# Query and key in two fp16 parts, and the two score products of a slot in different halves of the array's rows

**Profile.** How to read it: one execution, slowest core, us unless ns; L and a number is a source line. 1 busy time by engine, 2 the same in 40 slices (tenths; PEclk the granted TensorE clock), 3 DMA queues, 4 the chain that set the end, 5 groups by cost and what they waited for, 6 DMA issues and landing times.

```text
span 560.1 us, 8503 instructions
## 1 busy us (share of the span) xinstructions
PE 516.2 (92%) x2976; PEld 265.7 (47%) x2976; DVE 393.2 (70%) x798; ACT 307.2 (55%) x537; POOL 190.7 (34%) x182
## 2 busy tenths in 40 slices
PE   5388799889999999997999999989999999999996
PEld 2235244334444434443344245538644854585476
DVE  1689988798998979985997937892375147514743
ACT  0632697568885688864866955650264036403630
POOL 6138642546244472211101022450236024503430
PEclk9779899999999999998998999999999999999999
DMA  5997090701518006184030045230025003400310
GB/s 179 112 120 240 13 103 19 96 4 27 59 30 114 2 3 84 31 107 137 3 129 2 1 143 104 75 86 12 8 88 151 1 20 88 139 1 31 106 43 29
DMA packets 32123, 38.36 MB, mean 68 GB/s; under 512 B 5201, under 2 KB 24625, under 8 KB 32081
## 3 DMA queue, kind: packets, MB, share of 16 engines
q1 hardware_dynamic: 32080, 37.82, 33.5%
HBM read 22.86 MB, written 2.16 MB: 45 GB/s over the span
## 4 chain that ended last, share of the span: by engine, by line
PE 66%; DVE 19%; DMA 6%; issue 3%; SPq 2%; ACT 2%; POOL 1%; ACTq 0%; DVEq 0%
PE bank L682 21%; PE bank L772 13%; DVE mx L1173 7%; PE bank L713 7%; PE bank L697 7%; PE bank L731 6%; PE bank L563 2%; DMA linear<-wgT 2%; DVE rden L1048 2%; SPq L471 2%; PE bank L558 2%; PE bank L645 2%; DMA stack<-work 1%; DMA cw_dram<-feat_q 1%; DVE c_tok L1074 1%
## 5 line engine op out<-in xcount | busy, mean ns | idle before, releaser
L1173 DVE TENSOR_REDUCE mx<-bank 128x1 f32<-128x512 f32 x256 | 162.4, 680 | 28.2 <-PE bank L713 27.9
L841 ACT ACTIVATE probs_w<-bank 128x512 f32<-128x512 f32 x256 | 143.9, 599 | 52.2 <-PE bank L731 51.6
L682 PE MATMUL bank<-xT_sb,work 128*128 128x512 f16 (+1 forms) x672 | 147.0, 379 | 1.2 <-DVE v_sb L1122 1.2
L958 POOL TENSOR_TENSOR stack<-v_sb,stack 128x512 f16<-128x512 f32 (+1 forms) x56 | 68.7, 1233 | 141.5 <-ACT stack L833 141.5
L713 PE MATMUL bank<-stack 96*128 96x512 bf16 x256 | 99.7, 403 | 17.6 <-DMA stack<-work 10.7
L682 PEld LDWEIGHTS bank<-xT_sb,work 128*128 128x128 f16 (+1 forms) x672 | 66.6, 100 | 78.3 <-DVE v_sb L1122 1.7
L731 PE MATMUL bank<-stack 99*128 99x512 bf16 x256 | 97.2, 392 | 6.5 <-ACT probs_w L841 5.8
L817 ACT ACTIVATE v_sb<-bank 128x512 f32<-128x512 f32 (+1 forms) x56 | 33.2, 594 | 93.3 <-PE bank L682 93.2
L772 PE MATMUL bank<-probs_w,stack 128*128 128x256 f16 (+1 forms) x672 | 74.1, 273 | 1.6 <-DVE probs_w L1220 1.6
L772 PEld LDWEIGHTS bank<-probs_w,stack 128*128 128x128 f16 (+1 forms) x672 | 65.4, 97 | 10.6 <-DVE probs_w L1220 2.1
L697 PE MATMUL bank<-probs_w,v_sb 128*32 128x512 f32 x512 | 69.1, 612 | 0.6 <-ACT probs_w L841 0.4
(11 more groups left out here) (131 smaller groups left out, 569.9 us busy)
## 6 DMA issues: line engine op xcount, KB each, us to landing
stack<-work SPq DMA_DIRECT2D x96, 128.0 KB, 5.5
xT_sb<-xT SPq DMA_DIRECT2D x4, 512.0 KB, 7.1
x_sb<-x SPq DMA_DIRECT2D x1, 2048.0 KB, 16.7
mem_tok<-cw_dram SPq DMA_DIRECT2D x8, 256.0 KB, 3.4
v_sb<-cw_dram SPq DMA_DIRECT2D x8, 256.0 KB, 3.3
linear<-wgT SPq DMA_DIRECT2D x1, 1760.0 KB, 12.6
linear<-wuT SPq DMA_DIRECT2D x1, 1760.0 KB, 6.9
linear<-wdT SPq DMA_DIRECT2D x1, 1664.0 KB, 7.3
```

The lines of the kernel that those rows point to most:

```text
L682: ins = nc.tensor.matmul(dst[0:R, :], w[:, jw, c, f * P:f * P + R], xpair[b][:, jx, c, :], start=(c == 0 and p == 0), stop=(c == HC - 1 an ...
L841: nc.scalar.activation(probs[:, n % 8, :], banks[score_bank(n)][:, :], ACT.Exp, scale=SCALE)\
L958: nc.gpsimd.tensor_tensor(hid[0:R, n % HRING, 1, :], hfull[n % 2][0:R, :], hid[0:R, n % HRING, 0, :], ALU.subtract).then_inc(hid_low, 1)
L1173: nc.vector.tensor_reduce(mx[:, i % 2, h * TILES + t:h * TILES + t + 1], banks[max_bank(n)][:, :], AX_X, ALU.max)\
```

**Old kernel.**

- time, median of 3: 559.66 us (558.37 to 559.83)
- span of the profiled execution: 560.1 us
- TensorE busy: 516.2 us (92%)
- VectorE busy: 393.2 us (70%), of which the maxima 162.4 us (256 of 680 ns)
- ScalarE busy: 307.2 us (55%), of which the exponentials 143.9 us
- GpSimd busy: 190.7 us (34%)
- first maximum product, first score product: at 30.1 and 59.4 us
- last maximum product, last score product: at 303.1 and 323.1 us
- stacking transfers: 96 of 128 KB, 5.5 us each from issue to landing (median)

**Computes.**

```
q = x @ Wq.T; k = x @ Wk.T; v = x @ Wv.T          # x (4, 512, 256)
q = q*cos + rotate_half(q)*sin; k likewise        # then heads (4, 16, 512, 16)
mem_out = (qf @ (kf.T @ v)) / (qf . sum(kf)),     qf = elu(q) + 1, kf = elu(k) + 1
attn = softmax(q @ k.T / 4) @ v
combined = (g*mem_out + (1 - g)*attn) @ Wo.T,     g = sigmoid(gate)
x = layernorm(x + combined)
x = layernorm(x + sum_e cw_e * (silu(x@wg_e.T) * (x@wu_e.T)) @ wd_e.T + shared(x))
```

**Change tried.** Query and key are split in two fp16 parts (the second is the rest of the first), so three pairs of parts are stacked: 48 rows in place of 96. The negative maximum is divided by 256 and split in two fp16 parts, and its rows in the key's stack hold 256. Even heads of a group are stacked from partition 0, odd heads from partition 64; the host orders the features so that each transfer moves 64 partitions of the source into 16 of the stack. The lag between the two products grows from 32 to 33 slots, so that the maximum product and the score product of one slot belong to heads of different parity, and the timetable's entries that hang on the lag move with it. ScalarE's second split, GpSimd's third and two of its four operations on the maxima are gone. The stages "split2" and "split3" leave the timetables and "resid" becomes "low"; these tables, the renamed waits and semaphores are left out of the diff below.

```diff
-Q_PARTS = (0, 0, 0, 1, 1, 2)
-K_PARTS = (0, 1, 2, 0, 1, 0)
-KS = len(Q_PARTS) * D
+ROW_GROUPS = 2
+Q_ROWS = ((0, 1), (2,))
+K_ROWS = ((0, 2), (1,))
+KS = 3 * D
+MAX_PARTS = 2
+MAX_SCALE = 256.0
 RING = 6
-LAG = 32
+LAG = 33
...
-STACK_INC = 16 * 2 * len(Q_PARTS)
+STACK_INC = 16 * 2 * 3 * ROW_GROUPS
+PAIR = HG // ROW_GROUPS
...
+        put(i, LAG + u - 32, name, r)
...
-        put(i, u, "expert", n)
+        put(i, LAG + u - 32, "expert", n)
...
+def max_column(h, t):
+
+    return (h % ROW_GROUPS * PAIR + h // ROW_GROUPS) * TILES + t
...
-        part = [[work[:, 4096 + 512 * (3 * t + j):4608 + 512 * (3 * t + j)].bitcast(BF16)
-                 .rearrange("p (c t) -> p c t", c=HC) for j in range(3)] for t in range(2)]
+        part = [[work[:, 4096 + 512 * (2 * t + j):4608 + 512 * (2 * t + j)].bitcast(F16)
+                 .rearrange("p (c t) -> p c t", c=HC) for j in range(2)] for t in range(2)]
...
-        stack = sb("stack", [P, 2 * RING * HG * S], BF16)
-        qk = stack[:, :].rearrange("p (w r h t) -> p w r h t", r=RING, w=2, h=HG)
-        hid = stack[:, :].bitcast(F16).rearrange("p (n j t) -> p n j t", j=2, t=S)
+        stack = sb("stack", [P, 2 * RING * HG * S], F16)
+        qk = stack[:, 0:2 * RING * PAIR * S].rearrange("p (w r h t) -> p w r h t", r=RING, w=2, h=PAIR)
...
-        mres = sb("mres", [UNITS, P])
-        mpart = [sb(f"mpart{j}", [UNITS, 2, P], BF16) for j in range(3)]
+        mpart = sb("mpart", [UNITS, 2, MAX_PARTS, P], F16)
...
-        def first_rest(eng, nc_eng, of, b):
+        def low_part(eng, nc_eng, of, b):
 
             w, cs, done = split_step(of, b)
             eng.wait_ge(split1[w], done)
-            if w == 1:
-                eng.wait_ge(split3[0], done)
-            elif b > 0:
-                eng.wait_ge(split3[1], done - HC)
-            nc_eng.tensor_tensor(resid[:, cs, :], rot[w][:, cs, :], part[w][0][:, cs, :], ALU.subtract)\
-                .then_inc(resid_ready[w], cs.stop - cs.start)
-
-        def third_part(eng, nc_eng, of, b):
-
-            w, cs, done = split_step(of, b)
-            eng.wait_ge(split2[w], done)
-            nc_eng.tensor_tensor(part[w][2][:, cs, :], resid[:, cs, :], part[w][1][:, cs, :], ALU.subtract)\
-                .then_inc(split3[w], cs.stop - cs.start)
+            nc_eng.tensor_tensor(part[w][1][:, cs, :], rot[w][:, cs, :], part[w][0][:, cs, :], ALU.subtract)\
+                .then_inc(low[w], cs.stop - cs.start)
...
+                if pair == 0:
+                    sp.wait_ge(ones_ready, 2)
                 r = 2 * (pair % PAIRS)
-                for w, parts in ((0, Q_PARTS), (1, K_PARTS)):
-                    for n, j in sorted(enumerate(parts), key=lambda x: x[1]):
-                        sp.wait_ge((split1, split2, split3)[j][w], HC * b + c + 1)
-                        sp.dma_start(qk[n * D:(n + 1) * D, w, r:r + 2, :, :], part[w][j][:, c, :])\
-                            .then_inc(stacked[pair % PAIRS], 16)
+                for j, made in enumerate((split1, low)):
+                    for w, rows in enumerate((Q_ROWS, K_ROWS)):
+                        sp.wait_ge(made[w], HC * b + c + 1)
+                        for g in range(ROW_GROUPS):
+                            for n in rows[j]:
+                                sp.dma_start(qk[64 * g + n * D:64 * g + (n + 1) * D, w, r:r + 2, :, :],
+                                             part[w][j][64 * g:64 * g + 64, c, :]).then_inc(stacked[pair % PAIRS], 16)
...
-                for j in range(3):
-                    sp.dma_start(qk[KS + j:KS + j + 1, 0, G % RING, :, :], mpart[j][:, G % 2, :])\
-                        .then_inc(maxed[G % 2], 16)
+                for g in range(ROW_GROUPS):
+                    for j in range(MAX_PARTS):
+                        sp.dma_start(qk[64 * g + KS + j:64 * g + KS + j + 1, 0, G % RING, :, :],
+                                     mpart[8 * g:8 * g + 8, G % 2, j, :]).then_inc(maxed[G % 2], 16)
...
-                    nc.tensor.matmul(banks[max_bank(n)][:, :], qk[0:KS, 0, i % RING, h, t * P:(t + 1) * P],
-                                     qk[0:KS, 1, i % RING, h, :], start=True, stop=True).then_inc(max_ready, 1)
+                    r0 = 64 * (h % ROW_GROUPS)
+                    nc.tensor.matmul(banks[max_bank(n)][:, :], qk[r0:r0 + KS, 0, i % RING, h // ROW_GROUPS, t * P:(t + 1) * P],
+                                     qk[r0:r0 + KS, 1, i % RING, h // ROW_GROUPS, :], start=True, stop=True).then_inc(max_ready, 1)
...
-                        pe.wait_ge(maxed[j % 2], 48 * (j // 2 + 1))
-                        if j == 0:
-                            pe.wait_ge(ones_ready, 1)
+                        pe.wait_ge(maxed[j % 2], 16 * ROW_GROUPS * MAX_PARTS * (j // 2 + 1))
...
-                    nc.tensor.matmul(banks[bank][:, :], qk[0:KS + 3, 1, j % RING, h, t * P:(t + 1) * P],
-                                     qk[0:KS + 3, 0, j % RING, h, :], start=True, stop=True).then_inc(score_ready, 1)
+                    r0, r1 = 64 * (h % ROW_GROUPS), 64 * (h % ROW_GROUPS) + KS + MAX_PARTS
+                    nc.tensor.matmul(banks[bank][:, :], qk[r0:r1, 1, j % RING, h // ROW_GROUPS, t * P:(t + 1) * P],
+                                     qk[r0:r1, 0, j % RING, h // ROW_GROUPS, :], start=True, stop=True).then_inc(score_ready, 1)
...
-                        if kind == "split2":
-                            act.wait_ge(resid_ready[w], done)
-                            nc.scalar.activation(part[w][1][:, cs, :], resid[:, cs, :], ACT.Copy).then_inc(split2[w], cs.stop - cs.start)
...
-            ones2 = float(np.frombuffer(np.array([0x3F80, 0x3F80], np.uint16).tobytes(), np.float32)[0])
-            ones_rows = stack[KS:KS + 3, RING * HG * S:].bitcast(F32)
-            nc.gpsimd.memset(ones_rows, ones2).then_inc(ones_ready, 1)
-            pool.wait_ge(ones_ready, 1)
+            scale2 = float(np.frombuffer(np.array([MAX_SCALE, MAX_SCALE], np.float16).tobytes(), np.float32)[0])
+            for g in range(ROW_GROUPS):
+                scale_rows = stack[64 * g + 32:64 * g + 64, RING * PAIR * S:2 * RING * PAIR * S].bitcast(F32)
+                nc.gpsimd.memset(scale_rows, scale2).then_inc(ones_ready, 1)
+            pool.wait_ge(ones_ready, ROW_GROUPS)
...
-                        m, pt = mneg[:, G % 2, :], [x[:, G % 2, :] for x in mpart]
-                        link(nc.gpsimd.tensor_copy(pt[0], m))
-                        link(nc.gpsimd.tensor_tensor(mres[:], m, pt[0], ALU.subtract))
-                        link(nc.gpsimd.tensor_copy(pt[1], mres[:]))
-                        nc.gpsimd.tensor_tensor(pt[2], mres[:], pt[1], ALU.subtract).then_inc(mneg_split, 1)
+                            pool.wait_ge(maxed[G % 2], 16 * ROW_GROUPS * MAX_PARTS * (G // 2))
+                        m = mneg[:, G % 2, :]
+                        link(nc.gpsimd.tensor_copy(mpart[:, G % 2, 0, :], m))
+                        nc.gpsimd.tensor_tensor(mpart[:, G % 2, 1, :], m, mpart[:, G % 2, 0, :], ALU.subtract).then_inc(mneg_split, 1)
...
-                    ins = nc.vector.tensor_scalar(mneg[:, b % 2, :], g[0:UNITS, 0:P], -1.0, None, ALU.mult)
+                    ins = nc.vector.tensor_scalar(mneg[:, b % 2, :], g[0:UNITS, 0:P], -1.0 / MAX_SCALE, None, ALU.mult)
...
-                    nc.vector.tensor_reduce(mx[:, i % 2, h * TILES + t:h * TILES + t + 1], banks[max_bank(n)][:, :], AX_X, ALU.max)\
+                    nc.vector.tensor_reduce(mx[:, i % 2, max_column(h, t):max_column(h, t) + 1], banks[max_bank(n)][:, :], AX_X, ALU.max)\
...
-    order = np.array([(c * 8 + h) * D + d
-                      for c in range(HC) for d in range(D) for h in range(8)])
+    order = np.array([(c * 8 + g * HG + p * ROW_GROUPS + r) * D + d
+                      for c in range(HC) for r in range(ROW_GROUPS) for d in range(D) for g in range(2) for p in range(PAIR)])
```

More of the change, by code:

```diff
@@ L21 @@
 F32 = mybir.dt.float32
-BF16 = mybir.dt.bfloat16
 F16 = mybir.dt.float16
@@ L121 @@
 BEFORE = (
[3 rows of a table removed]
+    "cos_q0", "sin_q1", "sum_q.0", "q0", "split1_q.0", "q1", "cos_k0", "k0", "low_q.0", "sin_k1", "sum_k.0",
+    "split1_k.0", "k1", "v0", "low_k.0", "v1", "cos_q1", "sin_q0",
+    "sum_q.1", "exp_q", "sin_k0", "relu_q", "cos_k1", "sum_k.1", "split1_k.1", "split1_q.1",
 )
 PROJECT_FIRST = {
-    "feat_q": (3, 4), "resid_q.1": (3, 6), "split2_q.1": (3, 7), "split3_q.1": (3, 8), "resid_k.1": (3, 15),
-    "exp_k": (3, 15), "relu_k": (4, 8), "feat_k": (4, 9), "split2_k.1": (4, 10), "split3_k.1": (4, 13),
-    "kt0": (4, 14), "kt1": (4, 15), "memory": (5, 1), "mem0": (5, 1), "mem1": (5, 6), "mem2": (5, 12),
+    "feat_q": (3, 4), "low_q.1": (3, 6), "low_k.1": (3, 15),
+    "exp_k": (3, 15), "relu_k": (4, 8), "feat_k": (4, 9),     "kt0": (4, 14), "kt1": (4, 15), "memory": (5, 1), "mem0": (5, 1), "mem1": (5, 6), "mem2": (5, 12),
     "mem3": (6, 0),
@@ L185, in timetable @@
             put(i, u, name, (w, p))
-    for (name, r), (i, u) in (PROJECTION_WEIGHTS | ROUTING).items():
```

(40 more changed lines are left out.)

**Outcome.** About level: a run takes 0.43% more time than it did.

The changed kernel takes 561.65 us (median of 17 executions), the kernel before beside it 558.65 us; the ratio is 1.0043, 95% interval 1.0023 to 1.0063. It is slower by 0.4%, where 542 us was forecast. Medians and ratios leave out executions over 1.5% above the fastest of their kernel: two of these 17 (the median is the same with them) and one of four in the first experiment.

A forecast was written before the change was run, and what follows sets the result against it. From 70 to 320 us the prediction took VectorE's 219.7 us of work at 94% utilisation as the bound; 559.7 - 16 - 2.5 (start) + 0.8 (lag) = 542 us, range 529 to 556 (8 times in 10).

The forecast's parts named there:

- one piece of 0.22 us: In each attention slot, maximum and score products stream together, taking 0.22 us off the chain; 47 us over roughly 213 slots.
- 94% utilisation: From 70 to 320 us, VectorE's 219.7 us of work at 94% busy gives 234 us.
- the middle stretch: From 70 to 320 us, while both attention products run; 250 us before, forecast as 234 us.
- 16 us off 250: The saving forecast from 70 to 320 us, where both attention products run: 234 us in place of 250.
- the rival: Clock halved over a third of the attention, or halves not together and costly division changes: about 566 us; slower 0.09.
- At the start: Before the first product, third parts go and transfers carry half the bytes: 2 to 3 us less, 2.5 in the sum.
- The one slot more of lag: One slot more between the two products of the attention, claimed to cost about 0.8 us.
- The end: After 320 us, bound by TensorE on work that the change leaves alone; claimed to keep its length.

The follow-up runs named there:

- the first experiment: The changed kernel with both products of every head read from partition 0, so no two stream together: 618.40 us, ratio 1.1035 to the kernel before.

**Why the time did not fall.**

**The main cause.** Lowering the two products from 96 and 99 rows to 48 and 50 costs by itself what streaming them together gives back. With the lower products alone, in the kernel before, the time rose from 561.6 to 624.4 us (ratio 1.113). With everything of the change except the streaming together it was 618.4 us, 58 us above the kernel before beside it (560.3); with the streaming together it was 561.7 us against 558.7. So 58 us are lost and some 56 won back, which leaves the measured +0.4%.

**What the lower products cost.** With them alone the profiled span grew by 60.5 us, from 560.1 to 620.6. One part is the passages between these products and blocks of matmuls over all 128 rows (projections, transposes, the expert chunks set in): at full clock 88 ns more on the way in and 92 on the way out, and 95 of them make about 17 us. The rest, some 43 us, goes with the granted clock: 126 us at 0.5 (1.2 GHz) after the first score product, in place of 14 in the kernel before, although TensorE's busy share in the three long stretches is 100%. 112 us more at half the clock can cost up to 56. This division is worked out from the traces; no run measured one part without the other.

The Trainium skill says in "TensorEngine Tiling (Array Packing)", Key Properties, that a change of tiling mode, not just of tile, drains TensorE. The trace agrees, with those 88 and 92 ns. The Trainium skill says in "TensorE: Matmul & The Clock Gate", What's actually happening, that the clock is throttled by default and that activity releases it. The trace doesn't bear that out here: TensorE was 100% busy for 51.2 us and stayed at 1.2 GHz. That the height is behind the lower clock is shown by the two kernels that differ in it alone; how the chip comes to grant the clock was not shown.

**Right: the products stream together.** The prediction said that a slot would lose one piece of 0.22 us. Two products of different halves start together where both are free to go; in the profiled execution 185 of the 512 start within 50 ns of the product ahead of them (most of them within 4), so 370 products went in pairs, and 185 times 0.22 is 41 us. That isn't where most of the 56 us lies that the pairs are worth: with pairs the late part of the attention stays nearly all at full clock. From group 13 to the last exponential the changed kernel takes 71.1 us (6.8 of them at the low clock), and 113.0 (91.6) with both products forced into one half of the array: 41.9 of the 56.5 us between the spans. Early they do not: from 57 to 81 us it ran at 0.51 with TensorE 23.8 of 24 us busy, and groups 2 and 3 took 35.6 us in place of 29.5. Over the whole, the changed kernel was at the low clock for 35 us after the first score product, the kernel before for 14.

**The step that failed: "94% utilisation" of VectorE in the middle stretch, 16 us off 250.** The forecast bounded the stretch by VectorE's work at 94% and left TensorE's new costs out of the sum, only naming them in the rival. The stretch did not shrink: from group 2 to the last exponential the attention took 267.1 us in place of 264.3, and VectorE was busy for 212.3 of the 250 us, 85%. Its work was not the floor that mattered either: cutting each maximum from 680 to 417 ns took 61 to 65 us off the maxima and 9 to 11 us off the time, in the changed kernel and the kernel before alike. Groups 7 to 12, almost all at full clock, give the account: 112.6 us with the lower products and no pairs (3.4 of them at the low clock), 103.5 with pairs, 104.5 before. The pairs give 9.1 us there. 76 products start with their neighbour, worth 16.7 us at 0.22 each, but TensorE is idle for 9.5 us with them and 2.1 without, since it waits longer for the engines that read its results: between 160 and 260 us the weight load of a maximum product waited 25.4 us for VectorE, with both products in one half 14.6, in the kernel before 13.1.

```profile
PEld bank L710 <- DVE mx L1163: 25.4, 40, 1.5
```

```profile
PEld bank L713 <- DVE mx L1173: 13.1, 18, 1.2
```

(waits from 160 to 260 us: us in total, times, longest; changed kernel, then the kernel before.) With the maximum and the exponential both taken over half the columns, the changed kernel took 537.7 us and the kernel before 544.6: pairs and lower products together are worth 6.9 us net, so the waits hide a small gain and not the forecast one.

**The rival named the costs, not how they come.** The forecast's way to slower had the lower clock and a price for each change of the array's division, for 566 us in total; slower had a chance of 0.09. Both costs came: the clock of the span fell from 0.976 to 0.957, and a passage costs 0.18 us. But the rival wanted the clock halved over a third of the attention, because TensorE is idle between pairs, or halves that don't run together. The low clock took 35 of some 265 us, its longest piece with TensorE 23.8 of 24 us busy, and the halves did run together. That 566 is nearer to the measured 561.65 us than 542 is therefore in part luck.

**At the start** the forecast had 2 to 3 us; it was 6.2 (first maximum product at 23.9 against 30.1 us), the last transfer taking 2.4 in place of 8.1 us. The one slot more of lag was put at 0.8 us; groups 0 and 1 took 2.4 us more in all, with gaps and low clock in it. **The end** kept its length within 0.7 us, as forecast: 236.7 and 236.0 us after the last exponential. Before it, group 13 was 4.4 us shorter than before: the load of the expert weights landed in 7.0 us in place of 12.6, and ScalarE, which waited 5.7 us for it in the kernel before, waited 0.4. No run separates that.

**Open:** why the clock stays low in one stretch and not in another. A filler of 48 products in groups 1 to 3 brought 57 to 81 us from 0.51 to 0.86 of full speed and left the time at 562.4 us, with other short pieces of low clock later.

**What to carry to other kernels.**

Two products that stream together in halves of the array have a price that is paid first: lower each product's height alone, without pairing, and time that; only what the pairs give above it is gain. Count the passages between such products and full-height work, and look at the granted clock in stretches where TensorE is fully busy, since a busy engine at half clock looks the same in the busy shares. And when three engines are each 70 to 95% busy, in one program order and with rings of two or three banks, no single one of them is a floor to divide by: shorten each one's work in turn to see what it is worth.

**What was not expected of the hardware.**

- TensorE busy 100% for 51.2 us with products of 48 and 50 rows was granted 0.50 of full speed throughout; the same program with 96 and 99 rows had no stretch at that clock of over 14 us.
- Products of 48 rows one after the other start 0.22 to 0.23 us apart, about as with 96 rows; only their passage to or from 128-row matmuls costs more, 0.18 us for both ways. To value products in 32-column strips it costs no more than before.
